# Biases as TensorE products and normalising on ScalarE in an attention and gated feed-forward block

## The diff under test

The loop over batches is unrolled. The biases are split into three bf16 rows once and come into the accumulation as a product with a row of ones: one more matmul for each block in both projections. The VectorE bias adds go; v and y are copied out of PSUM by ScalarE, and the rotary product reads PSUM. Wo and bo are centred once, so that the mean of y is taken as zero, and x1 is one VectorE instruction in place of two. Three normalisations move from VectorE to ScalarE as scale and shift; GpSimd computes each shift with one more small instruction. Rounding the weights moves from VectorE to GpSimd, with three instructions per weight in place of two. The bias loads move to ScalarE's queue, and the strings of letters are new on every engine.

```diff
-            with eng.Fori(0, NB - 1) as b:
+            for b in range(NB - 1):
                 body(b, b + 1)
...
# TensorE, project and times_wo
+                nc.tensor.matmul(psA[:, 1 + t % 2, 0:NQKV], ones_rows[:], bias_rows[:, QKV], start=True, stop=False)
                 for k in range(KT):
                     mm = nc.tensor.matmul(psA[:, 1 + t % 2, 0:NQKV], xnT[:, t % 2, k * P:(k + 1) * P],
-                                          wqkv[:, k, :], start=(k == 0), stop=(k == KT - 1))
+                                          wqkv[:, k, :], start=False, stop=(k == KT - 1))
...
+                nc.tensor.matmul(psX[:, 0:D], ones_rows[:], bias_rows[:, BO], start=True, stop=False)
...
# ScalarE
+                nc.scalar.activation(xn[:, t, :], x_pre[:, t, :], ACT.Identity, bias=sh1[:, t:t + 1],
+                                     scale=rt1[:, t:t + 1]).then_inc(xn_ready, 1)
+                nc.scalar.activation(vones[:, t, :, 0:HD], psA[:, 1 + t % 2, NQK:NQKV].rearrange("p (g d) -> p g d", g=NG),
+                                     copy).then_inc(v_ready, 1)
+                nc.scalar.activation(y[:, t % 2, :], psX[:, 0:D], copy).then_inc(y_ready, 1)
+                nc.scalar.activation(xs[:, t % 2, :], x1[:, t, :], ACT.Identity, bias=sh3[:, t:t + 1],
+                                     scale=rt3[:, t:t + 1]).then_inc(xs_ready, 1)
+                nc.scalar.activation(z2[:, t % 2, :], down_bank(t)[:, 0:D], ACT.Identity, bias=sh4[:, t:t + 1],
+                                     scale=rt4[:, t:t + 1]).then_inc(z2_ready, 1)
...
+                nc.scalar.activation(junk[0:n, :], v, copy, scale=-1.0 / D,
+                                     accum_out=wmean[0:n, k:k + 1]).then_inc(w_mean, 1)
+                act.wait_ge(w_mean, k + 2 if k < KT else 1)
+                nc.scalar.activation(v, v, ACT.Identity, bias=wmean[0:n, k:k + 1], scale=1.0).then_inc(centred, 1)
...
# VectorE
-                nc.vector.tensor_tensor(y[:, t % 2, :], psX[:, 0:D], bo_b[:], ALU.add).then_inc(y_ready, 1)
...
-                nc.vector.tensor_tensor(x1[:, t, :], z[:, t % 2, :], x_res[:, t, :], ALU.add).then_inc(x1_ready, 1)
+                nc.vector.scalar_tensor_tensor(out=x1[:, t, :], in0=y[:, t % 2, :], scalar=rt2[:, t:t + 1],
+                                               in1=x_res[:, t, :], op0=ALU.mult, op1=ALU.add).then_inc(x1_ready, 1)
...
# GpSimd
+                nc.gpsimd.tensor_scalar(sh[:, t:t + 1], rt[:, t:t + 1], mv[:, t, 0:1], -1.0, ALU.mult,
+                                        ALU.mult).then_inc(shift_done, 1)
...
+                nc.gpsimd.tensor_scalar(q16[:, i, :], raw[:, i, :], thr[:, i, 0:1], None,
+                                        ALU.is_gt).then_inc(w_low, 1)
+                nc.gpsimd.tensor_scalar(q_low[:], raw[:, i, :], thr[:, i, 1:2], None, ALU.is_lt).then_inc(w_low, 1)
+                pool.wait_ge(w_low, 2 * (i + 1))
+                nc.gpsimd.tensor_tensor(q16[:, i, :], q16[:, i, :], q_low[:], ALU.subtract).then_inc(w_q, 1)
...
-            pool.wait_ge(rope_in, 16)
```

More of the change, by code:

```diff
@@ L33 @@
 FROM = 1
+ROWS = 3
 A_UNITS = [(qi, j) for qi in range(NT) for j in range(qi + 1)]
@@ L60 @@
          "keep_values", "t": "turn_out", "n": "normal", "b": "turn_back", "w": "times_wo", "y":
[4 rows of a table removed]
-         "split_next", "N": "turn_next_max", "o": "total", "z": "quantise", "W": "turn_weights"}
[5 rows of a table added]
+         "total", "z": "quantise", "W": "turn_weights"}
 def numbered(n):
@@ new lines @@
+    "mmssmssmmsvvmmsssmvssmmmssvsssmmsstmsssmmvvmmsssmvssmmssQmsmmvmsmmsstsmsmmssvmssmmssvssvssmsmsqsmmvs"
+    "smsmssmvvmmsmstssmmssvsmsmsmssbsvssmmsssbmmssmvvmsssmmvssmmvmsmssmmsmsvmsmmstssmmsmssvsEssvsEPssqEss"
+    "PssvvvEsssPEPEsPsEvsssPEssPsssPssstssvvvKtsssbvswssMwsMswssswMssvsssTvMMsssvssMMssTvsssMMTvsssMMTvMv"
+    "GtOGbOMwMMwGwMOwMGTMOGOTMGTOTMMGOGOGOGOdMdMMGOMGMOMMdMMdMMdMMdMMddN"), STEPS)
+TENSOR_LAST = ordered((
+    "mmssmsmsmmsssmmsvsmmmsssQmmvsssmmsmsssmmvvmsssmmtssmmvmsssmmvsmmmsssmvmsmmsssmvsmssmmssvssmmssvssqmm"
+    "ssmsmssmvvsssmmmtsmssvsmmssvsssmmsssmmsQssmmmvvmmssstmmsmsvmsmmsvssmmmssvmsssmmsvsmssmssvssmmssqvssm"
+    "mmsssvmmvssmmtssmmssmvsssmmmssvssmmssmsvmssmmssmsvbssmmmssmbmsvmssmvsmmsstmmsmssvssmsvsssvsssqvsssss"
+    "vsssvssstsvsssvssssssvvssstbsswsswsswssswsssvssTvssvssTvssTvssTsssvssvGvOtGbOwGwOwGwOGTOGTOTTGOGOGOd"
+    "dGOGOGOdddddd"), STEPS)
@@ L123 @@
 SCALAR_START = ordered((
-    "EEEPEEEEPEPPPPKWWWWWWq"), START_STEPS, SCALAR_STEPS)
+    "EEPEVPEVEVPEVEVPEVPPVVKWWWWWeeWq"), START_STEPS, SCALAR_STEPS)
 SCALAR_WHOLE = ordered((
-    "ssssssssssssssssssssvQssssssssssssssssssssssssssqssssssvsssssssssssssssvssssssQsssssssssssssssssssss"
-    "qssssssvsssssssssssssssvsbssssbsssssssssssssssssssEsssssEvEqEEssssEEssEssssssssssssssvKbssssssssssss"
-    "ssssssTssssssssTssTvTgbpgpggTppggTTTpgpgppggppggppN"), STEPS, SCALAR_STEPS)
+    "ssssssssQssssssssssssvssssssssssssssssssssssssssqsssssssvsssssssssssssssvsssssssQssssssssssssssssssq"
@@ L129 @@
+    "ssssssvsssssssssssbssssssssvsssssCCssssbssssssssCsEsssCEssqssssECVVCEsssEVCEvssVVCEsssEssVssVssssVss"
+    "vKsbsssUssUssUsssUsscsTsscsssssssTcssscTsssTvgbgpUpUUgUcTgpcgTcTcpTgppggpgpgppgffgppffffNff"), STEPS, SCALAR_STEPS)
 SCALAR_LAST = ordered((
-    "ssssssssQsssssssssssvsssssssssssssssssssssssssssqsssssssvssssssssssssssssvssssQsssssssssssssssssssss"
-    "ssqvsssssssssssssssssssssvssssssssssssssbsssssbsssssssqssssssvssssssssssssvssssbsssssssssssssTssTsss"
-    "TsssssssssTvggbppggpgpTpgTTTpgpggpgppggpp"), STEPS, SCALAR_STEPS)
+    "ssssssssssssQsssssssvsssssssssssssssssssssssssssqsssssvssssssssssssssssQssvsssssssssssssssssssssssqs"
@@ L134 @@
+    "sssssvssssssssssssssssssssssbsvsssbsssssssssssssssssqssssssssvsssssssssssssvsssbssUssUssUsssUcsssssT"
+    "csssTcscTssssssTsssvggbpUpgUUpUgcgTpcTcTcTgppggpgppfgfpggppffffff"), STEPS, SCALAR_STEPS)
 VECTOR_START = ordered((
-    "PPRRPPRRPPRRoPPRRzzzmmmmmmmmmmmmmmmmmmmmmmmmmmmmmmmmmmmmi"), START_STEPS)
+    "PRPPRRPPRRPRoPRPRmmmmmmmmmmmmmmmmmmmmmmmmmmmmmmmmmmmmiu"), START_STEPS)
 VECTOR_WHOLE = ordered((
-    "mmmmmmmmmmmmmmmmmmAmmmmmmtmmmmmmmmmAmmmnimmmmmmmmmmmmAmmmmAtmmmnBmmmAAmmmmmmmmAmmmtmmmniAmmmmmmmmmtB"
@@ L138 @@
-    "mmmmmnCmmmCmmCCmmmmmmmmmmmmmmmmmtiCnCCCPRPPRRPPRRPPRPRRtntnwyMZMwryaMZwMxyMZrXMarwacyxZxXMrMXaclxXcl"
-    "MclMMltnMMMgMwMyZMwryaZwxyrZgXawrxyacZggxrXXalxcMXclMclMlggMMggMMMdMdDgDMMgfMfMgMgMdDMMdfDMMfdDIdfDf"
-    "dDdDff"), STEPS)
+    "mmmmmmmmmmmmmmmmmmAAmmmmtmmmnmmmmmmmmmmmiAmmmmmmmmmmmAmmmmmmmmmmtmnmmmmmAmmmtmmmmmmniAmmmmmmmAmmmmmt"
+    "nmmBmmmmmmmAmmmmmmmmmmmmmmmiBtnPPRRPRPRPRPRPPRtRntnyZMyaZMaxxyXXMyZZlaMMaxxXMMXlMMlMlMtngMMgyZMMayxZ"
+    "MXyaZgyxZaXlxaXMMxXlglMlggggMMggMdDdMDMgMMgMMdDMMdDMMdMDMdDMMIdDdD"), STEPS)
@@ L141 @@
 VECTOR_LAST = ordered((
-    "mmmmmmmmmmmmmmmmmmmmmmmmmmmmmmmmtmnmmmimmmmmmmmmmmmmmmtnmmmmmmmmmtnmmmmmmmmmmmmimmmmmmmtmmmmmmmmmmmm"
-    "nmmmmmmmmmmmmmmmmmitntntnwyZwyrZawyxZrXaracxxXwXlycZclraxXlclgtngwyZgwryagZwxyrZwayxrXXZagcxrXaclxXc"
-    "lclglgdDdDffgggdDggdDffdDdDffdDdDff"), STEPS)
+    "mmmmmmmmmmmmmmmmmmmmmmmmmtmmmmmmmmmnmmimmmmmmmmmmmmmmtnmmmmmmmmmmmmmmmtnmmmmmmmimmmmmmmmmmmtmmmmmmmm"
+    "nmmmmmmmmmmmmmmmmtmintntnyZyaZxXyZaxyZaaXxxXXlllltnggyZayZgxXyaZxyXZgaaxxXXllllgggggdDdDgggdDdDdDdDd"
@@ L146 @@
+    "DdD"), STEPS)
 GPSIMD_START = ordered((
-    "P"), START_STEPS, GPSIMD_STEPS)
+    "Pzzz"), START_STEPS, GPSIMD_STEPS)
 GPSIMD_WHOLE = ordered((
-    "sssssssskssssBssssssssBssssPssssZZZXsZXsXsXspZZZXpZXXXppppppDDpfpfpDpDffDDffDDff"), STEPS, GPSIMD_STEPS)
+    "ssssssksssssssssssssBssBsssPssssZZXXZZsXsXsspZpZXZZXXXppppppppDDffppDDffDDffDDff"), STEPS, GPSIMD_STEPS)
 GPSIMD_LAST = ordered((
-    "sssssksssssssssssssssssssssssZZZXXXZsXssspZpZZpXZXXXppppDDffpppDppDffDDffDDff"), STEPS, GPSIMD_STEPS)
+    "sssssssssssssssssssssksssssssZZXZZXXXsssspZpZXZZXXXppppppDDfppfppDDffDDffDDff"), STEPS, GPSIMD_STEPS)
@@ L198, in build @@
         wo = sb("wo", [P, KT, D])
-        bqkv = sb("bqkv", [P, NQKV])
-        bo_b = sb("bo_b", [P, D])
+        bias = sb("bias", [ROWS, NQKV + D])
+        less = sb("less", [ROWS, 2])
+        bias_rows = sb("bias_rows", [ROWS, NQKV + D], BF16)
+        ones_rows = sb("ones_rows", [ROWS, P], BF16)
+        wmean = sb("wmean", [P, KT + 1])
+        junk = sb("junk", [P, D])
         w1T = sb("w1T", [P, KT, HT * P], F16)
@@ L203, in build @@
         w3T = sb("w3T", [P, HT, D], F16)
+        q_low = sb("q_low", [P, HT * D], F16)
         zero = sb("zero", [P, 1])
@@ L241, in build @@
         rt1, rt2, rt3, rt4 = (sb(f"rt{i}", [P, NT]) for i in range(4))
+        sh1, sh3, sh4 = (sb(f"sh{i}", [P, NT]) for i in (0, 2, 3))
         hT = probs[:].rearrange("p a b c -> p (a b c)").bitcast(F16)[:, 0:NC * 2 * HT * CH].rearrange(
@@ L260, in build @@
             "ln1_bn", "ln1_stats", "ln1_var", "ln1_rstd", "xn_ready"))
-        xnT_mm, xnT_ready, qkv_mm, qk_ready, v_ready, rope_done, tok_cleared, tok_ready = (sem(n) for n in (
```

(128 more changed lines are left out.)

64 lines of the change are left out of this document (8 added, 56 removed), and 9 rows, old and new, of the table KINDS.

## The program it belongs to

```python
def _layernorm(x, axis=-1, eps=1e-05):
    m = jnp.mean(x, axis=axis, keepdims=True)
    v = jnp.var(x, axis=axis, keepdims=True)
    return (x - m) / jnp.sqrt(v + eps)
# attention
q = (x @ Wq + bq); k = (x @ Wk + bk); v = (x @ Wv + bv)   # then rotary positions on q and k
attn = softmax(causal(q k^T)) * 256 ** (-0.5)
return (attn @ v) @ Wo + bo
# feed-forward with weights rounded to -1, 0, 1
def _quantize(w):
    gamma = jnp.mean(jnp.abs(w))
    return jnp.clip(jnp.round(w / (gamma + 1e-8)), -1.0, 1.0)
hidden = sigmoid(x @ _quantize(w1).T) * (x @ _quantize(w2).T)   # 704 wide
return hidden @ _quantize(w3).T
# together
x = x + _layernorm(attention(_layernorm(x)))
x = x + _layernorm(feed_forward(_layernorm(x)))
```

## Baseline

| What | Value |
|---|---|
| Time, median of 3 | 797.14 us (797.08 to 799.52) |
| Profiled execution: its own time / its span | 800.27 / 797.6 us |
| Busy: TensorE / VectorE / ScalarE / GpSimd | 724.3 / 647.3 / 480.5 / 250.5 us |
| Chain of waits: TensorE / VectorE / issue | 78% / 10% / 5% |
| VectorE, bias adds (L804, L809, L877) | 15.6 + 6.8 + 13.3 us |
| VectorE, normalising (L797, L891, L914, L943) | 12.2 + 14.5 + 16.3 + 17.2 us |
| VectorE, rounding the weights (L959, L962) | 3.0 + 5.5 us |

### Its profile

One profiled execution on the slowest core, in us unless ns is written; L12 is line 12 of the kernel. 1 busy time (PEld: TensorE's weight loads), 2 busy tenths in 40 slices (PEclk: granted clock), 3 DMA queues, 4 the chain that ended last, 5 costly groups with the idle time before them and its releaser, 6 DMA issues.

```text
span 797.6 us, 16772 instructions
## 1 busy us (share of the span) xinstructions
PE 724.3 (91%) x4678; PEld 338.9 (42%) x4678; DVE 647.3 (81%) x1389; ACT 480.5 (60%) x1030; POOL 250.5 (31%) x441
## 2 busy tenths in 40 slices
PE   2688999999997999999988999999989999999975
PEld 1423344454544344454445344455445433334433
DVE  4997999877986998986988899886998897855654
ACT  3615787777342778857442678867542678777431
POOL 3001023113465031121457222211456321213466
PEclk9878999999999999999999999999999999999989
DMA  6040000001002200001001300001000200000001
GB/s 217 21 138 1 1 2 2 1 1 41 16 7 65 93 1 1 2 2 40 15 1 41 122 2 2 1 2 37 18 2 27 80 1 1 1 2 1 1 15 39
DMA packets 19711, 21.22 MB, mean 27 GB/s; under 512 B 2720, under 2 KB 17312, under 8 KB 19616
## 3 DMA queue, kind: packets, MB, share of 16 engines
q1 hardware_dynamic: 19616, 20.06, 8.3%
HBM read 11.67 MB, written 4.19 MB: 20 GB/s over the span
## 4 chain that ended last, share of the span: by engine, by line
PE 78%; DVE 10%; issue 5%; ACT 2%; POOL 2%; DMA 1%; SPq 0%; DVEq 0%; POOLq 0%; ACTq 0%
PE psF L529 17%; PE psF L506 16%; PE psA L485 15%; PE psF L584 8%; PE psA L421 5%; PE psX L555 4%; DVE pmax L838 3%; PE psA L488 3%; PE psX L539 2%; PE psX L605 2%; PE psA L605 2%; PE psX L427 1%; POOL rt L1008 1%; PE psA L410 1%; PE psX L548 1%
## 5 line engine op out<-in xcount | busy, mean ns | idle before, releaser
L838 DVE TENSOR_REDUCE pmax<-psA 128x4 f32<-128x512 f32 x576 | 365.6, 683 | 43.7 <-PE psA L485 33.1
L692 ACT ACTIVATE probs<-psF 128x512 f32<-128x512 f32 (+3 forms) x768 | 328.5, 493 | 118.7 <-PE psF L506 115.6
L485 PE MATMUL psA<-kpad,qta 128*128 128x512 bf16 x576 | 200.0, 389 | 8.7 <-DVE pmax L838 4.6
L506 PE MATMUL psF<-qtb,kpad 128*128 128x512 bf16 (+3 forms) x768 | 196.9, 331 | 9.2 <-issue 6.3
L1039 POOL TENSOR_SCALAR_AFFINE_SELECT probs<-probs 128x512 f32<-128x512 f32 x128 | 82.1, 642 | 379.0 <-ACT probs L692 378.9
L506 PEld LDWEIGHTS psF<-qtb,kpad 128*128 128x128 bf16 x768 | 69.4, 98 | 134.7 <-ACT probs L692 75.4
L529 PE MATMUL psF<-probs,vones 128*32 128x512 f32 (+3 forms) x1152 | 117.0, 496 | 0.0
L485 PEld LDWEIGHTS psA<-kpad,qta 128*128 128x128 bf16 x576 | 55.2, 99 | 92.8 <-DVE pmax L838 54.3
L1056 POOL TENSOR_TENSOR probs<-gt,probs 128x512 f16<-128x512 f32 x48 | 55.2, 1160 | 42.4 <-ACT probs L729 42.4
L1008 POOL TENSOR_TENSOR rt<-ve,neghalf 128x1 f32<-128x1 f32 (+1 forms) x104 | 62.0, 596 | 8.6
L719 ACT ACTIVATE sg<-psF 128x512 f32<-128x512 f32 x48 | 28.1, 593 | 50.7 <-PE psF L584 50.7
(11 more groups left out here) (96 smaller groups left out, 753.2 us busy)
## 6 DMA issues: line engine op xcount, KB each, us to landing
x_pre<-in_L_attn_x SPq DMA_DIRECT2D x8, 512.0 KB, 4.0
kpad<-ktall SPq DMA_DIRECT2D x64, 64.0 KB, 2.0
x_res<-in_L_attn_x SPq DMA_DIRECT2D x4, 1024.0 KB, 8.0
out<-outb SPq DMA_DIRECT2D x32, 128.0 KB, 1.7
probs<-in_L_ffn_w SPq DMA_DIRECT2D x2, 640.0 KB, 7.4
probs<-in_L_ffn_w SPq DMA_DIRECT2D x1, 704.0 KB, 9.3
wqkv<-in_L_attn_Wq SPq DMA_DIRECT2D x1, 256.0 KB, 4.7
wo<-in_L_attn_Wo SPq DMA_DIRECT2D x1, 256.0 KB, 8.4
```

The costliest lines, as they stand in the source:

```text
L485: mm = nc.tensor.matmul(psA[:, bank, :], qta[:, g % 2, qi * P:(qi + 1) * P], kpad[:, g, :, j * P:(j + 1) * P], start=True, stop=(j < qi))
L506: nc.tensor.matmul(psF[:, U % S_BANKS, 0:CH - skip], kpad[:, g, h, j * P:(j + 1) * P], qtb[:, g % 2, c * CH + skip:(c + 1) * CH], start=Tr ...
L692: nc.scalar.activation(probs[:, Q % RING, h, 0:n], psF[:, U % S_BANKS, 0:n], ACT.Exp).then_inc(exp_done, 1)
L838: nc.vector.tensor_reduce(pmax[:, qi, :, j], psA[:, max_bank(g, u, banks)[0], :].rearrange("p (h k) -> p h k", h=GH), AX.X, ALU.max).then_ ...
```

## On the chip

New time over old: 1.0333, so slower.

| | Before | After |
|---|---|---|
| Time, median | 797.11 us | 823.29 us |
| Ratio, 95% interval | | 1.0333 (1.0307 to 1.0359) |
| Profiled execution: time / span | 800.27 / 797.6 us | 823.42 / 821.7 us |

What follows compares the result with a forecast made beforehand. The prediction took TensorE to bound the steady batches and VectorE the stretch before them (20 to 40 us). Its sum was 797.1 + 10 - 9 - 8 - 5 + 0.5 = 785.6, say 785 us, range 769 to 798.

Steps and rivals of the forecast that it cites:

- +10 us: TensorE in the batches: 64 bias products add 8.7 us by their columns, with some switching about 10 us.
- -8 us: Start: no 6.14 us rotary-table wait and less VectorE work; of 20 us only part comes through, 8 us saved.
- beside the 36 maxima: Start: GpSimd's rounding of three weights, 25 to 30 us, runs beside these maxima and should just fit.
- -9 us: Ends of loop passes: without the loop three TensorE stops in "issue" go, 9 us saved.
- -5 us: Batches: VectorE falls by about 88 us outside the rounding, so TensorE's 9.5 idle us per batch shrink by 1 or 2.
- +0.5 us: Tail: one small added GpSimd step costs 0.5 us.
- The rival named: Bias products cost 19 us, TensorE waits at the start for the rounding, losing its gain: 805 us; chance of slower 0.13.

## Review

### Why the prediction was wrong

**Main cause of the result.** The bias products on TensorE, and next to them the rounding of the weights on GpSimd. The products are the largest single cost. Put alone into the kernel before, they cost 23.3 us (797.6 to 820.9); taken out of the changed kernel they gave back 18.3 us (823.3 to 805.0). Why they cost 5 us less in the changed kernel was not parted. The rounding, put back on VectorE alone, gave back 8.3 us (815.0). With both undone, and so without any biases, the kernel took 798.1 us, the time of before, since two smaller parts cancel there: the written-out batches give 7.1 us, and the moved work with its new orders costs 7.5 (798.1 against 790.6 for the kernel before with only its loop written out). By runs, then, 18.3 + 8.3 + 7.5 - 7.1 = 27.0 us, against 26.2 measured.

**Where the forecast went off.** It said 785.6 us, and 823.3 were measured, 37.7 more. The products were 8.3 us dearer than forecast (18.3 for 10), GpSimd's rounding cost 8.3 where nothing was put for it, and the loop gave 1.9 less (7.1 for 9). The largest miss lies in the gains from the moved work: start, lighter VectorE and tail were to give 12.5 us together, and the moved work cost 7.5, so 20.0 us. These four make 38.5, so they add up to the miss within 1 us.

**"+10 us" for the products.** They were priced by their columns (8.7 us) with a little for switching. The columns were priced right: the same 64 products only 8 columns wide took 8.4 us less. The mis-sized term is the fixed cost, 14.5 us for 64 such narrow products, 0.23 us each, where the prediction allowed 1.3 us for all of them. Much of it isn't in the product's own row but in its neighbours, whose slots grow by about 0.10 us on each side. There the trace shows lost overlap: in the kernel before, the first weight load of a projection of q, k and v starts 0.11 us (median) ahead of its matmul, and with a product in front of it 0.002 us. TensorE is busy 95% of a batch, so most of the cost shows in the time.

**"-8 us" at the start.** It became +11.3 us in the trace (first score product at 67.4, then 78.6 us). Four things were taken wrongly:
- The rounding on GpSimd was priced at 25 to 30 us "beside the 36 maxima", and took 35.1 us on the chain of waits. The forecast's own 3.5 us for each of nine instructions would make 31.5. The subtraction was priced well (3.5 forecast, 3.09 measured), the two comparisons were not priced from any row; they took 4.17 us each, against 1.01 on VectorE. Nor did even 25 us fit beside the maxima, which take 21.6 us back to back. TensorE waits 2.20 us for the last rounding step, and five of the 36 maxima stand behind it.
- The rounding was taken to run beside VectorE at no cost to it. Two VectorE instructions (sums of the rotary products) beside the comparisons took 2.48 and 3.40 us in place of 0.49, and the first keys and maxima waited for them: the maxima start at 48.6 us, and at 45.5 with the rounding on VectorE, though VectorE first rounds for 8.4 us there.
- The 6.14 us wait for the rotary table did go, but VectorE now waits for the biases (3.5 us) and splits their rows ahead of its first statistics (they start at 8.63 us, before at 4.78), and four shifts on GpSimd and the normalising on ScalarE stand behind the statistics. The first projection starts at 18.7 us, before at 15.4.
- The first eight projections each carry a product, 0.46 us each.

**"-9 us" for the loop.** The direction held, and one stop was counted too many: the chain shows two stops in "issue", 3.10 and 3.22 us, and none ahead of the last batch. Writing out the batches alone gave -7.1 us.

**"-5 us" from a lighter VectorE.** Nothing of it came. VectorE's busy time fell by 67 us with the rounding in it, where about 88 us without the rounding were forecast. With neither products nor GpSimd's rounding the changed kernel is still 7.5 us slower than the kernel before with only its loop written out. The profiled executions of the two differ by 9.8 us (797.6 and 787.8): 3.4 before the first score product, 0.2 up to the first copy of the keys, 1.2 and 1.5 in the two middle batches, and 3.5 from the last copy to the end. VectorE was 85% busy in the steady batches, but its load was not what kept TensorE waiting: with 17 us less of VectorE's work in 185 us TensorE is idle for 9 us, and for 8 with the heavier VectorE. The moved steps hang TensorE on ScalarE and on one more GpSimd instruction. At the down product TensorE's wait for the normalised output is 8.1 us in place of 1.9. Whether the longer way through shift and scale causes this, or the new orders, stays open: the two were not parted.

**"+0.5 us" for the tail** was right: from the start of TensorE's last matmul to the end it takes 5.7 us before and 6.2 us after.

**The rival named** (products at twice their price, rounding not hidden, 805 us) had both mechanisms. Its 19 us for the products is near what they cost, though by doubling the columns' price. It fell short by 18 us, since it gave the start no loss beyond a lost gain (0 for +11.3 us), kept 9 us for the loop and still counted a little gain from VectorE.

### What to carry to other kernels

Where TensorE bounds a stretch, a bias as an extra small matmul is dear even with 3 rows and 8 columns: here 0.36 us for each of full width, more than half of it fixed, while VectorE's adds (0.41 and 0.49 us) ran on an engine with room to spare in those stretches. Relieving an engine that isn't the bound bought nothing here; a gain needs a wait of the bounding engine that ends on it, so read what that engine's waits name before moving work. Price a move to GpSimd by a row of the very same form, and look at what VectorE does beside it. Stops at the ends of loop passes are read straight from the chain, and came back in full when the loop was written out.

### What the runs showed of the hardware

- A product of 3 rows and 128 weights between matmuls of 128 rows cost about 0.10 us on either side beyond its own slot, whether 4-byte (the transposes) or 2-byte (the f16 group) work stood ahead of it, and as much with 8 columns as with 384. What goes with it is the lead of the weight loads: at all 64 products it is at most 0.03 us, and at most 0.003 us for the projection behind. The change of element type doesn't do this by itself. In the kernel before, matmuls with weights of 128 rows by 128 columns (`128*128` in the rows) that follow others of this shape, but of another type, keep a median lead of 0.12 us (148 places). Where that shape meets the `128*32` of the values' product, the lead is 0.03 us or less at all 302 places. So it goes with the shape of the weights in these traces; a product of 128 rows, which would test it, was not run. The Trainium skill, "TensorE: Matmul & The Clock Gate", section "Weight-path perf modes — Fast Weight Load (FWL) and DoubleRow", says that weights that are not FP32 load faster when there are 128 of them; the trace agrees (91 ns for the product's weights and 98 ns for a 128x128 bf16 load, 193 ns for the projection's f32 load).
- GpSimd's comparison of f32 against a per-partition value costs 2.7 ns an element (4.17 us for 1536), more than its subtraction of two f16 inputs (2.0 ns). The Trainium skill, "GPSIMD Engine Reference", section 3.1, gives about 2.6 cycles an element as the floor of two-input instructions; no run here shows GpSimd's clock, so the two can't be compared from these traces.
- Beside GpSimd's comparisons a VectorE instruction with two f32 inputs (128x320, bf16 out) took 2.48 and 3.40 us in place of 0.49. With the rounding on VectorE the same two took 0.49 us. The maxima beside the later comparisons ran on at their 0.6 us.
- TensorE's granted clock was 0.68 of 2.4 GHz from 40 to 60 us in the changed kernel, so part of the stretch ran at 1.2 GHz; it was 1.00 from 34 to 38 us and 0.50 from 42 to 50, and fell while TensorE waited 5.86 us for the slowed VectorE instructions. With the rounding on VectorE it was 0.91 there, but in the kernel before, whose rounding is on VectorE too, 0.77. What share of the 8.3 us is the clock's was not measured.
